# Diagonal score blocks copied by ScalarE and decayed by GpSimd; feed-forward normalisation and rounding numbers on ScalarE

## The edit

In all units but the last two, the diagonal block is copied out of `side_ps` by ScalarE at the end of the step before, and GpSimd multiplies it by the decay in place ahead of its subtraction. VectorE keeps the old operation in the last two units. TensorE and the loads wait for the copy (`diag_copied`) where they waited for the decay. In the feed stage ScalarE centres and normalises in two operations (with the sign turned, which the modulation row undoes), and makes the rounding numbers ("magic") with a square and an addition, where VectorE masked the exponent and scaled it. The step that lowered the inverse of the scale is folded into the multiplication that follows. VectorE's order in an iteration is regrouped.

```diff
+        def decay_diagonal(unit, g):                      # gpsimd
+            n = diagonals_before(unit, g)
+            pool.wait_ge(diag_copied, n + 1)
+            if n > 0:
+                pool.wait_ge(diag_shifted, n)
+            nc.gpsimd.tensor_tensor(diag[:, g % 2], diag[:, g % 2], diag_decay[:].unsqueeze(1).broadcast_to([P, UH, P]),
+                                    ALU.mult).then_inc(diag_decayed, 1)
...
             for g in range(DIAG):
+                if unit < LATE:
+                    decay_diagonal(unit, g)
                 shift_diagonal(unit, g)
...
-            pe.wait_ge(diag_decayed, diagonals_before(unit, g))
+            pe.wait_ge(diag_copied, diagonals_before(unit, g))
...
+        def copy_diagonal(b, u, g):                       # scalar
+            n = diagonals_before(UNITS * b + u, g)
+            act.wait_ge(diag_ready, n + 1)
+            if n >= 2:
+                act.wait_ge(diag_exp_done, n - 1)
+            nc.scalar.activation(diag[:, g % 2], side_ps[:], ACT.Copy).then_inc(diag_copied, 1)
...
                         diagonal_exp(*steps_back(b, u, g, 1))
+                if is_diagonal((g + 1) % STEPS) and unit + (g == STEPS - 1) < LATE:
+                    copy_diagonal(*steps_on(b, u, g))
                 if g == 1 and not first:
                     copy_out(unit - 1, 1)
...
-                if is_diagonal((g + 1) % STEPS) and not (last and g == STEPS - 1):
+                if is_diagonal((g + 1) % STEPS) and LATE <= unit + (g == STEPS - 1) < UNITS * B:
                     decay_diagonal(*steps_on(b, u, g))    # vector
...
+def scale_step(nc, step, x, unit_x, scale_part, floor):
+    n = x.shape[-1] // FP4_BLOCK
+    amax, scale, inverse = (scale_part[:, i, 0:n] for i in range(3))
+    if step == 0:
+        return nc.vector.tensor_reduce(amax, in_blocks(x), AX.X, ALU.max, apply_absolute_value=True)
+    if step == 1:
+        return nc.vector.scalar_tensor_tensor(scale, amax, 1.0 / 6.0, floor[:, 0:n], ALU.mult, ALU.max)
+    if step == 2:
+        return nc.vector.reciprocal(inverse, scale)
+    return nc.vector.scalar_tensor_tensor(in_blocks(unit_x), in_blocks(x), 1.0 - 2.0 ** -24, by_block(inverse),
+                                          ALU.mult, ALU.mult)
...
-    H2_STEPS = 9
-    HID_STEPS = 8
+    H2_STEPS = 6
+    HID_STEPS = 5
...
+        def centre(b, i):                                 # scalar
...
+            nc.scalar.activation(centred[:], x1[i][:], ACT.Identity, bias=mean_var[:, 0:1],
+                                 scale=-1.0).then_inc(centred_ready, 1)
+        def normalise(b, i):
...
+            nc.scalar.activation(normed[:], centred[:], ACT.Copy, scale=rstd[:]).then_inc(normed_ready, 1)
+        def input_magic(b, i):
...
+            act.wait_ge(h2_step, H2_STEPS * n + 4)
+            nc.scalar.activation(magic[:], unit_x[:], ACT.Square, scale=MAGIC_ROOT).then_inc(h2_squared, 1)
+            act.wait_ge(h2_squared, n + 1)
+            nc.scalar.activation(magic[:], magic[:], ACT.Identity, bias=magic_base[:]).then_inc(h2_magic, 1)
+        def hidden_magic(b, i):                           # the same for hid
...
         def iteration(b, i):                              # scalar
+            if tile_at(b, i, MODULATE):
+                normalise(*tile_at(b, i, MODULATE))
             if tile_at(b, i, TURN_INPUT):
                 copy_turned(*tile_at(b, i, TURN_INPUT))
+            if tile_at(b, i, ROUND_INPUT):
+                input_magic(*tile_at(b, i, ROUND_INPUT))
+            if tile_at(b, i, HIDDEN):
+                hidden_magic(*tile_at(b, i, HIDDEN))
             if tile_at(b, i, TURN_HIDDEN):
                 copy_hidden(*tile_at(b, i, TURN_HIDDEN))
+            if tile_at(b, i, NORM):
+                centre(*tile_at(b, i, NORM))
...
-        def normalise(b, i):                              # vector
-            n = TILES * b + i
-            dve.wait_ge(rstd_ready, n + 1)
-            dve.wait_ge(scaled_ready, n)
-            nc.vector.tensor_scalar(normed[:], x1[i][:], mean_var[:, 0:1], rstd[:], ALU.subtract,
-                                    ALU.mult).then_inc(normed_ready, 1)
...
+            for step in range(4):                         # vector, iteration
+                if now_input:
+                    round_input(*now_input, step)
+                if now_hidden:
+                    round_hidden(*now_hidden, step)
+            if now_norm:
+                residual(*now_norm)
+                statistics(*now_norm, 0)
+                statistics(*now_norm, 1)
+            if now_input:
+                round_input(*now_input, 4)
+            if now_norm:
+                statistics(*now_norm, 2)
+            if now_input:
+                round_input(*now_input, 5)
+            if now_hidden:
+                round_hidden(*now_hidden, 4)
             if tile_at(b, i, DOWN):
                 residual_out(*tile_at(b, i, DOWN))
```

More of the change, by code:

```diff
@@ L50 @@
 QUANT_STEPS = 10
+MAGIC_ROOT = (2.0 ** 22 / 6.0) ** 0.5
+MAGIC_BASE = 2.0 ** 24 / 3.0
 IC = -(-FF // P)
@@ L505, in attend_stage @@
     DIAG_EXP = 1
+    LATE = UNITS * B - 2
     OUTS = 4
@@ L554, in attend_stage @@
     scores_ready, pv_done = sem("scores_ready"), sem("pv_done")
-    diag_ready, diag_decayed, diag_shifted, diag_exp_done = (
-        sem("diag_ready"), sem("diag_decayed"), sem("diag_shifted"), sem("diag_exp_done"))
+    diag_ready, diag_copied, diag_decayed, diag_shifted, diag_exp_done = (
+        sem("diag_ready"), sem("diag_copied"), sem("diag_decayed"), sem("diag_shifted"), sem("diag_exp_done"))
     out_copied = sem("out_copied")
@@ L637, in step @@
                 sp.wait_ge(exp_done, SCORE_TILES * unit)
-                sp.wait_ge(diag_decayed, 2 * DIAG * unit)
+                sp.wait_ge(diag_copied, 2 * DIAG * unit)
                 load_shift(unit, 1)
@@ L684, in _ @@
             nc.gpsimd.memset(up[1][i][KROWS:KROWS + 3], -1.0).then_inc(minus_ones_set, 1)
+        pool.wait_ge(const_loaded, 16)
         pool.wait_ge(minus_ones_set, UNITS + 2)
+        def decay_diagonal(unit, g):
[5 more added lines that the diff above has]
+                                    ALU.mult).then_inc(diag_decayed, 1)
         def shift_diagonal(unit, g):
             n, hf, at = diagonals_before(unit, g), g // TILES, g % DIAG * P
-            pool.wait_ge(diag_decayed, n + 1)
+            pool.wait_ge(diag_copied if unit >= LATE else diag_decayed, n + 1)
             if n > 0:
@@ L723, in turn_maxima @@
             if unit > 0:
-                pe.wait_ge(diag_decayed, 2 * DIAG * unit - DIAG)
+                pe.wait_ge(diag_copied, 2 * DIAG * unit - DIAG)
             pe.transpose(turned_max, max_parts[:].rearrange("p t n -> p (t n)"), ident_bf[:])
@@ L850, in unit_steps @@
                     copy_out(unit, 0)
+        copy_diagonal(0, 0, 0)
         for u in range(UNITS):
@@ L903, in decay_diagonal @@
             dve.wait_ge(diag_ready, n + 1)
-            if n >= 2:
-                dve.wait_ge(diag_exp_done, n - 1)
+            dve.wait_ge(diag_exp_done, n - 1)
             nc.vector.tensor_tensor(diag[:, g % 2], side_ps[:], diag_decay[:].unsqueeze(1).broadcast_to([P, UH, P]),
-                                    ALU.mult).then_inc(diag_decayed, 1)
+                                    ALU.mult).then_inc(diag_copied, 1)
         gu = w["wgu"][:].rearrange("p k n -> p (k n)")
@@ L920, in round_weights @@
                     dve.wait_ge(exp_done, SCORE_TILES * (UNITS * (B - 1) + 1))
-                    dve.wait_ge(diag_decayed, 2 * DIAG * (UNITS * (B - 1) + 1))
+                    dve.wait_ge(diag_copied, 2 * DIAG * (UNITS * (B - 1) + 1))
                 else:
@@ L950, in _ @@
             maxima(0, 1, i)
-        decay_diagonal(0, 0, 0)
         for u in range(UNITS):
@@ L961, in attend_stage, with in_blocks, by_block, quantise_step @@
     st.close()
-def quantise_step(nc, step, x, buf, scale_part, last_steps_on="vector"):
+def in_blocks(v):
+    return v.rearrange("p (n c) -> p n c", c=FP4_BLOCK)
+def by_block(v):
+    return v.unsqueeze(2).broadcast_to([P, v.shape[-1], FP4_BLOCK])
+def quantise_step(nc, step, x, buf, scale_part):
     width = x.shape[-1]
@@ L972, in quantise_step @@
     unit_x, magic = buf[0][:, 0:width], buf[1][:, 0:width]
-    by_block = lambda v: v.unsqueeze(2).broadcast_to([P, n, FP4_BLOCK])
-    in_blocks = lambda v: v.rearrange("p (n c) -> p n c", c=FP4_BLOCK)
     if step == 0:
@@ L990, in quantise_step @@
         return nc.vector.tensor_tensor(unit_x, unit_x, magic, ALU.add)
-    engine = nc.gpsimd if last_steps_on == "gpsimd" else nc.vector
     if step == 8:
-        return engine.tensor_tensor(unit_x, unit_x, magic, ALU.subtract)
-    return engine.tensor_tensor(in_blocks(x), in_blocks(unit_x), by_block(scale), ALU.mult)
+        return nc.vector.tensor_tensor(unit_x, unit_x, magic, ALU.subtract)
+    return nc.vector.tensor_tensor(in_blocks(x), in_blocks(unit_x), by_block(scale), ALU.mult)
```

(89 more changed lines are left out.)

## The program it belongs to

```python
scores = jnp.einsum('bhqd,bhkd->bhqk', qh, k_rec) / math.sqrt(d)
decay = jnp.exp(-LAMBDA_DECAY * jnp.abs(t[:, None] - t[None, :]))
attn = jax.nn.softmax(scores * decay[None, None, :, :], axis=-1)
...
def fp4_quant_dequant(x):                    # blocks of 16, grid 0 .5 1 1.5 2 3 4 6
    scale = jnp.maximum(jnp.max(jnp.abs(xb), axis=-1, keepdims=True) / 6.0, 1e-12)
    xn = xb / scale
    return _GRID[jnp.searchsorted(_MID, jnp.abs(xn))] * jnp.sign(xn) * scale
...
h = _layernorm(x, axis=-1) * (1 + ca) + sa
x = x + ga * attention(h)
h = _layernorm(x, axis=-1) * (1 + cb) + sb
x = x + gb * fp4_linear(silu(fp4_linear(h, w_gate)) * fp4_linear(h, w_up), w_down)
```

## The kernel as it stood

| | |
|---|---|
| time, median of 3 runs | 2673.78 us (2671.31 to 2674.13) |
| profiled execution, its time and span | 2674.12 us, 2672.3 us |
| PE busy | 2484.6 us (93%) |
| DVE busy | 2374.9 us (89%) |
| ACT busy | 1535.5 us (57%) |
| POOL busy | 977.2 us (37%) |
| 1000 to 1200 us (attention): PE, DVE, ACT, POOL busy | 199.30, 181.72, 156.55, 40.96 us |
| 2100 to 2600 us (feed): PE, DVE, ACT, POOL busy | 488.31, 500.00, 98.79, 331.79 us |

### One profiled run, no edit

The page is one execution under the profiler, slowest core; times in us unless marked ns, Lnnn a source line. Parts: engine busy times, 40 slices in busy tenths (PEclk is TensorE's granted clock), DMA queues, the critical chain, the costliest instruction groups (busy, mean ns, idle before and its releaser), DMA issues. The chain is left out here.

```text
span 2672.3 us, 40226 instructions
## 1 busy us (share of the span) xinstructions
PE 2484.6 (93%) x12710; PEld 1014.2 (38%) x12710; DVE 2374.9 (89%) x4564; ACT 1535.5 (57%) x2984; POOL 977.2 (37%) x865
## 2 busy tenths in 40 slices
PE   5888759999999999999999999999868999999998
PEld 3333303333333333333333333333224555555555
DVE  5988778999899998999989899899658999999996
ACT  3666605877778787777877778777721121112111
POOL 3666531212122121221212212122216666666664
PEclk9767758999999999999999999999968999999999
DMA  4787975657566475675756647464111111121110
GB/s 147 241 258 239 272 135 154 141 106 151 115 131 145 106 151 114 130 145 110 147 115 132 143 111 150 111 134 117 40 55 53 51 54 53 52 54 52 54 36 18
DMA packets 273762, 315.49 MB, mean 118 GB/s; under 512 B 38032, under 2 KB 182160, under 8 KB 273424
## 3 DMA queue, kind: packets, MB, share of 16 engines
q1 hardware_dynamic: 264336, 304.54, 47.7%
q10 hardware_dynamic: 9216, 8.39, 0.9%
HBM read 225.78 MB, written 85.46 MB: 116 GB/s over the span
## 5 line engine op out<-in xcount | busy, mean ns | idle before, releaser
L871 DVE CUSTOM_DVE_ANT_0 unread<-max_ps,toeplitz_sb 128x1024 bf16<-128x1024 f32 x1024 | 1217.3, 1221 | 134.2 <-PE max_ps L716 117.4
L828 ACT ACTIVATE probs<-score_ps 128x512 f32<-128x512 f32 (+1 forms) x2048 | 1056.9, 570 | 374.8 <-PE score_ps L745 275.0
L693 POOL TENSOR_TENSOR diag<-diag,shift 128x512 f32<-128x512 f32 x256 | 333.9, 1304 | 1237.5 <-DVE diag L906 1233.7
L716 PE MATMUL max_ps<-k_low,q_low 96*128 96x512 bf16 x2048 | 719.8, 393 | 27.4 <-DVE ident_bf L862 17.9
L773 PE MATMUL pv_ps<-probs,v 128*32 128x512 f32 x4096 | 545.8, 605 | 0.0
L740 PE MATMUL score_ps<-q_up,k_up 99*128 99x512 bf16 (+3 forms) x1280 | 410.0, 321 | 6.5 <-ACT probs L828 5.2
L745 PE MATMUL score_ps<-q_low,k_low 99*128 99x512 bf16 (+3 forms) x1280 | 406.3, 319 | 5.6 <-ACT probs L828 4.7
L1288 PE MATMUL gu_ps<-wgu_t,turned 128*128 128x512 f32 (+1 forms) x768 | 315.8, 561 | 0.8 <-DVE hid L1451 0.8
L740 PEld LDWEIGHTS score_ps<-q_up,k_up 99*128 99x128 bf16 x1280 | 123.8, 97 | 419.5 <-ACT probs L828 391.9
L716 PEld LDWEIGHTS max_ps<-k_low,q_low 96*128 96x128 bf16 x2048 | 195.3, 98 | 183.5 <-DVE row_max L871 85.2
L745 PEld LDWEIGHTS score_ps<-q_low,k_low 99*128 99x128 bf16 x1280 | 124.6, 98 | 255.6 <-ACT probs L828 181.2
(11 more groups left out here) (151 smaller groups left out, 2718.0 us busy)
## 6 DMA issues: line engine op xcount, KB each, us to landing
shift<-max_whole_dram SPq DMA_DIRECT2D x64, 1024.0 KB, 8.1
splits<-parts SPq DMA_DIRECT2D x128, 384.0 KB, 2.7
q_low<-splits SPq DMA_DIRECT2D x192, 128.0 KB, 7.2
k_low<-splits SPq DMA_DIRECT2D x192, 128.0 KB, 8.5
q_up<-splits SPq DMA_DIRECT2D x192, 128.0 KB, 10.3
k_up<-splits SPq DMA_DIRECT2D x192, 128.0 KB, 11.5
v_padded<-v_out SPq DMA_DIRECT2D x64, 256.0 KB, 3.7
v<-v_padded SPq DMA_DIRECT2D x32, 512.0 KB, 12.9
```

The lines of the kernel that those rows point to most:

```text
L693: nc.gpsimd.tensor_tensor(diag[:, g % 2], diag[:, g % 2], shift[:, hf, :, at:at + P], ALU.subtract).then_inc(diag_shifted, 1)
L716: mm = pe.matmul(max_ps[:, i % 2, half * HALF:(half + 1) * HALF], low[0][u][0:KROWS, h, qb * P:(qb + 1) * P], low[1][u][0:KROWS, h, half * ...
L828: nc.scalar.activation(probs[:, g % PROBS, h, first:end], score_ps[:, i % 2, first:end], ACT.Exp).then_inc(exp_done, 1)
L871: nc.vector.tensor_tensor_reduce(unread[:, i % 2, :], max_ps[:, i % 2, :], toeplitz[:, at:at + S], 1.0, -3.0e38, ALU.mult, ALU.max, row_ma ...
```

## Measured

Run time went down by 1.8%.

The changed kernel takes 2626.05 us (2622.44 to 2628.24) against 2673.95 us (four runs of each): a ratio of 0.9821, with a 95% interval of 0.9804 to 0.9838.

A forecast was written before the change was run, and what follows sets the result against it. It took VectorE as the feed stage's limit, then TensorE, and in attention VectorE's decay, then ScalarE's fuller diagonal steps. The sum was 2673.8 - 27 (feed) + 15 (attention), about 2662 us, with 2636 to 2684 in 8 cases of 10.

The forecast's parts named there:

- The direction and the limit: Whole kernel: faster at a chance of 0.64; in the feed stage TensorE becomes the limit in place of VectorE.
- 27 us won in the feed stage: Feed stage: TensorE's waits, some 0.45 us a tile, are won over about 60 full iterations, 27 us.
- 15 us lost in attention: Attention: ScalarE's added copy makes each of 30 units 0.5 us longer, 15 us.
- The change takes the normalisation (1.43 us a tile) and the masking and scaling off VectorE, which then ends well inside an iteration: Feed stage: VectorE, busy all the time at 10.0 us a tile, loses these operations and stops being the limit.
- TensorE then becomes the limit, so only its waits can be won: 11.7 us for y_out and 10.7 us for the rounded hidden tile in 500 us, some 0.45 us a tile: Feed stage: TensorE is nearly full, so the gain is its waits for these two tiles, 27 us in all.
- the same 60 iterations: Feed stage: about 60 full iterations, by which the 0.45 us a tile was multiplied to give 27 us.
- A step with four full exponentials then holds 2.18 + 0.63 + 0.60 us, about 3.2 us without the overlaps: Attention's diagonal steps: ScalarE's load with the added copy of about 0.60 us, where its idle time was 0.52 us.
- a unit of attention 0.5 us longer: Attention: ScalarE's fuller diagonal steps lengthen each unit by 0.5 us; 30 units make 15 us.
- the overload: Attention: ScalarE's copy overfills diagonal steps with four full exponentials, one also holding the output copy; 0.5 us a unit.
- TensorE needs about 2.9 us for such a step: Attention's diagonal steps: against 3.01 us each before, at most 0.1 us a step can be won, some 24 us over 240.
- GpSimd's two operations of 1.27 and 1.28 us fit in it: Attention's diagonal steps: GpSimd's two operations, forecast at some 1.3 us, fit within a step.

## Afterwards

### Why the prediction was wrong

The direction and the limit were right: the kernel got faster, and in the feed stage TensorE became the limit. The sum was not: it had 27 us won in the feed stage and 15 us lost in attention. The runs have 40.6 us won with the feed part alone and 7.3 us won with the attention part alone, 47.9 us together.

**The main cause** of the gain is that the feed stage was paced by VectorE and GpSimd holding each other up. Some of VectorE's instructions last until an instruction of GpSimd's ends, and the profile counts this wait, called a stand here, as busy time; GpSimd waits for VectorE's rounding. The shorter rounding with its regrouped order, with the normalisation still on VectorE and attention as before, gained 38.2 of the feed part's 40.6 us: an iteration fell from 10.07 to 9.40 us, where TensorE's own work sets it. This is shown from both sides on the kernel that had only its normalisation moved: 0.33 us more work for VectorE in each iteration, ahead of a stand, cost nothing (2663.4 against 2663.6 us), and leaving out GpSimd's subtraction of 1.68 us gained 34 us.

How much VectorE stood can be estimated from the shortest time of the same instruction in the same kernel. Before, the normalisation took 1.43 us (0.40 at the least), the scaling of 16 numbers 0.66 (0.16) and the mask of the input tile 0.82 (0.28): about 2.1 of the 10.07 us. With the shorter rounding alone it was about 0.8 us, most of it in the multiplication of the hidden tile by the inverse scale (1.40, 0.88 at the least). So VectorE's own work, about 8 us, would have fitted into TensorE's 9.39 us before the change. That work fell too, by an estimated 1 us; no run parts this from the fewer stands, nor the new order from the shorter rounding.

**"The change takes the normalisation (1.43 us a tile) and the masking and scaling off VectorE, which then ends well inside an iteration".** The end was right, with VectorE busy for 362 of 450 us after the change, but the price read a busy time as work. The 1.43 us of that operation held about 0.4 us of work, for it takes 0.41 us where GpSimd is not in its way; the rest was the wait for GpSimd's 1.68 us subtraction, which the profile counts as busy. Moved alone, it gained 10.1 us, because the next such operation, the scaling of 16 numbers, took over the stand and grew from 0.66 to 1.20 us. The Trainium skill describes such a stand (SBUF — State Buffer, section "Who interferes with whom"): VectorE in a mode that uses two ports shares a port pair with GpSimd, and whoever issues first keeps it for the whole instruction; with two inputs in SBUF it contends with a GpSimd instruction that reads SBUF. The traces agree in their times: before the change the normalisation ended at 2307.65 us, 0.15 us after GpSimd's operation, and with the normalisation moved the scaling ended at 2292.70 us, 0.02 us after GpSimd's. No run changed the port use alone, so that the port pair is the mechanism is not shown here; that these operations end with GpSimd's is.

**"TensorE then becomes the limit, so only its waits can be won: 11.7 us for y_out and 10.7 us for the rounded hidden tile in 500 us, some 0.45 us a tile".** The waits are those for VectorE's output sum y_out and for GpSimd's hidden tile. The term was mis-sized: 0.68 us a tile were won. Idle time begins in the profile's rows at the modelled end of the matmul before, and a matmul that does not wait starts before that end. Start to start, the wait for y_out that the rows gave as 0.23 us was 0.38 us, and the product and the transposes that followed waits took 0.14 us less without them. With 0.68 us and the same 60 iterations the sum would have had 41 us. The Trainium skill warns of TensorE's busy share (Perfetto Trace Analysis, section "Identifying the Most-Contended Engine"): it is no good measure of how close a kernel is to roofline, because pipelined matmuls look smaller in the trace. The traces agree that it misleads: TensorE was busy for 439 of 450 us, 98%, and then did 7% more.

**"A step with four full exponentials then holds 2.18 + 0.63 + 0.60 us, about 3.2 us without the overlaps".** From this ScalarE was to make a unit of attention 0.5 us longer, 15 us in all. The term had the wrong sign: the attention part alone won 7.3 us. The step holds 2.92 us, since back to back an exponential costs 0.485 us, the copy 0.48 and the diagonal exponential 0.52, not 0.54, 0.60 and 0.63. TensorE no longer waits for VectorE's decay (in 1000 to 1200 us its weight loads had waited 12.0 us for it), six of the eight steps take 2.85 to 2.94 us from start to start on TensorE (2.90 to 3.10 before), and the copy fills time in which ScalarE had waited for TensorE's scores. Only the step that also holds the copy of the output is longer (3.43 us, 3.03 before), so the overload came there and not in the others. From the first diagonal step of a unit to the first step behind the last, TensorE's starts are 23.66 us apart before and 23.40 us after: 0.26 us a unit, 7.8 us over 30 units. That TensorE needs about 2.9 us for such a step, and that GpSimd's two operations of 1.27 and 1.28 us fit in it, was right.

### What to carry to other kernels

An operation far longer than its shape explains, 16 numbers in 1.20 us, can be a wait in disguise: look at what ends when it ends, before its busy time is booked as work to be moved. Where two engines stand for each other, taking an operation away may only move the stand to the next one; shorten what stands in the way, or take away the kind of operation that stands. Price waits on TensorE and room on ScalarE from start to start, not from the listed durations and idle times.

### What the runs showed of the hardware

VectorE's operation with a scalar and two tensors in SBUF also takes longer beside GpSimd's: on 128x704 it took 0.88 us at the least and 1.42 us in the median after the change. GpSimd stands in turn: its product of 128x256 with both inputs in SBUF took 1.01 us where VectorE's two-input operation ran into it (GpSimd from 2311.53, VectorE from 2311.07 to 2311.95) and 0.72 us at the least in the same kernel. VectorE's block maxima of the input tile and its sums from PSUM, which read one tensor from SBUF at most, kept a mean of 0.41 to 0.42 us in all traces.
